# Rolling three quarters of a hand-scheduled attention loop into a loop on the chip

## The chip, the cores and the metric

The kernel runs on one core of one Trainium2 chip. The metric is the device time of one execution in microseconds (us). A core has a matrix engine (PE, whose weight loads are shown apart as PEld), a vector engine (DVE), an activation engine (ACT), a general engine (POOL), and SP, which issues transfers. Each engine has a sequencer of its own that reads its own stream of instructions; engines meet at semaphores.

## What is computed

Two sequences of 1024 positions with 128 features are layer-normed; an RWKV block and an attention block with low-rank experts read the result, and both are added to the input:

```python
x = L0_attn_x                      # (2, 1024, 128)
xn = _layernorm(x, axis=-1)
x = x + _L0_attn_ref(xn, ...) + _L0_ffn_ref(xn, ...)
# _L0_attn_ref (RWKV): scan over T of max/exp/log per channel, then a gated 128-512-128 MLP
# _L0_ffn_ref (attention): 16 heads of 8 features, weights main + 2 of 8 low-rank experts
attn = jax.nn.softmax(jnp.einsum('bhsd,bhtd->bhst', q, k), axis=-1)
ctx = jnp.einsum('bhst,bhtd->bhsd', attn, v)
```

## The kernel before

The program is written engine by engine, without a scheduler: each `@block` function emits one engine's instructions in the order in which that engine runs them, and every dependence is a `wait_ge` on a semaphore.

A first part (norms, gates, projections) ends at about 105 us. The main part works on the 32 heads as 16 pairs (`PAIRS`), each in 8 steps (`KEY_TILES`): 128 steps. Four sets of buffers (`SETS`) are used in turn, so the schedule repeats every four pairs, 32 steps. In the same 32 steps one quarter of the RWKV block is done (`branch`, `product`).

One step holds, on PE, four fills (L1122: a first 128x512 product of two bf16 operands, needed only for the row maxima, into one of three PSUM banks), eight score products (L1204) and four value products (L1215, f32, each two passes). DVE takes the maximum of each fill (`tensor_reduce`, L1018), which frees the bank: a fill waits on `a_read`, a reduction on `a_ready`. ACT takes the exponentials (`exps`, L835) and frees the score banks through `b_read`. Once a pair PE transposes the maxima of the next (L1116), DVE copies them (L1013), POOL splits them in three bf16 parts (`split_max`, L595 to L601), SP copies these with six transfers into a row block that the scores need (`place_max`, L426), and PE waits for them at the head of the next pair (`max_in`).

What sets the order is `program`, which all five engines call with their own `head` (step 0 of a pair), `rest` (steps 1 to 7) and `tail`. `p` is the pair, `j` its place among the four sets and `it` the quarter. The helpers take `p` and `it` as plain numbers or as values that an engine computes while it runs; with plain numbers every awaited count is a constant, and every address of a transfer too. Before, all 16 pairs are written out with plain numbers.

Of the kernel before, what the change touches and what calls it, by code (L numbers as in the profile page):

```python
# [12 lines left out]
PAIRS = B * HEADS // 2  # L13
# [17 lines left out]
SETS = 4  # L31
# [18 lines left out]
def build(nc, x, cols, mats, rows, gw1, gb1, gw2, gb2, out):  # L50
# [4 lines left out]
    with ctx:  # L55
# [325 lines left out]
        def program(eng, head, rest, tail):  # L381


            head(0, 0, 0)
            for p in range(PAIRS):
                rest(p, p % SETS, p // SETS)
                if p + 1 < PAIRS:
                    head(p + 1, (p + 1) % SETS, (p + 1) // SETS)
            tail()
# [10 lines left out]
        def _(sp):  # L400
# [101 lines left out]
            def tail():  # L502
# [7 lines left out]
                sp.wait_ge(out_done, 16 * CHUNKS)  # L510

            program(sp, head, rest, tail)


# [3 lines left out]
        def _(pool):  # L518
# [165 lines left out]
            def rest(p, j, it):  # L684
                for step in range(1, KEY_TILES):
                    branch(j * KEY_TILES + step, it)
                    if step == SPLIT_STEP and (not isinstance(p, int) or p + 1 < PAIRS):
                        split_max(p + 1, (j + 1) % SETS, it, j + 1)

            program(pool, head, rest, lambda: None)  # L690


# [3 lines left out]
        def _(act):  # L696
# [157 lines left out]
            def tail():  # L854
                copy_ctx(PAIRS - 1, SETS - 1, (PAIRS - 1) // 2)

                for n in range(CHUNKS):
# [3 lines left out]
                    a.activation(den_T[:, n, :], den_T[:, n, :], ACT.Exp, scale=-1.0).then_inc(den_step, 1)  # L861

            program(act, head, rest, tail)


# [444 lines left out]
```

## Time and profile before

| | us |
|---|---|
| median of 3 runs | 511.81 |
| lowest, highest | 511.38, 513.66 |
| the profiled execution's own time | 511.81 |
| its span, first to last instruction | 510.1 |

The profiled execution took the median time; 1.7 us of it lie outside the span. The span is about 105 us of preparation, four repeats of the 32 steps, of 97.6 us each, and some 15 us of output. A matmul's end is modelled in such a profile, so a busy PE is not PE at its peak. Waits and register work of a sequencer are not counted as busy; a name with q (PEldq, DVEq, SPq) is a record of the sequencer.

### The profile page before, as it was taken

How to read it: one execution, taken by the hardware profiler on the slowest of the kernel's cores; microseconds unless marked ns; L12 is line 12 of the kernel's file. 1: busy time of each engine (PE TensorE's matmuls, PEld its weight loads, DVE VectorE, ACT ScalarE, POOL GpSimd, SP SyncE). 2: the span in 40 equal slices, each digit the busy share in tenths (PEclk: the TensorE clock that was granted, in tenths of full speed). 3: DMA queues.
4: the chain of work that ended last, by engine and by line, in shares of the span. 5: the costliest groups of instructions: out<-in, count | busy, mean ns of one | idle time of the engine just before them, and what ended most of it. 6: DMA issues, size and time to landing. Idle time of an engine off the chain costs nothing.

```text
span 510.1 us, 8216 instructions
## 1 busy us (share of the span) xinstructions
PE 446.7 (88%) x3134; PEld 140.5 (28%) x3134; DVE 399.3 (78%) x668; ACT 355.0 (70%) x452; POOL 183.8 (36%) x215
## 2 busy tenths in 40 slices
PE   4429549989999999999999999999999999999994
PEld 3115212222222222222222322222233222222243
DVE  1688959979998887999988779999876999980023
ACT  2865202237897885779978746898885778979951
POOL 9264920203165423121842313146412131654200
PEclk9858959959999999999999999999999999999998
DMA  6001426110203020202021102112020112010305
GB/s 217 0 1 48 132 74 199 23 30 2 70 7 73 13 61 19 57 12 63 28 48 47 28 26 50 47 29 67 9 71 6 56 18 50 2 28 2 104 22 165
DMA packets 51676, 25.54 MB, mean 50 GB/s; under 512 B 37428, under 2 KB 41652, under 8 KB 51636
## 3 DMA queue, kind: packets, MB, share of 16 engines
q1 hardware_dynamic: 51104, 24.85, 18.0%
q8 instruction: 25, 0.41, 0.3%
q10 hardware_dynamic: 532, 0.16, 0.2%
q14 instruction: 15, 0.12, 0.1%
HBM read 14.31 MB, written 9.44 MB: 47 GB/s over the span
## 4 chain that ended last, share of the span: by engine, by line
PE 56%; DVE 24%; ACT 12%; DMA 5%; issue 2%; SPq 2%; DVEq 0%; ACTq 0%
PE banks L1215 17%; DVE neg_half L1018 14%; PE banks L1204 12%; PE banks L1122 12%; PE banks L1177 8%; ACT probs L835 8%; DVE run L976 3%; PE banks L1131 2%; PE banks L1143 2%; DMA k_main<-k_dram 1%; DMA x_sb<-in_x_dram 1%; ACT qk_f L794 1%; DMA parts<-ctx_dram 1%; ACT qk_f L792 1%; DVE parts L952 1%
## 5 line engine op out<-in xcount | busy, mean ns | idle before, releaser
L1018 DVE TENSOR_REDUCE neg_half<-banks 128x1 f32<-128x512 f32 x512 | 319.2, 683 | 33.1 <-PE banks L1122 32.0
L835 ACT ACTIVATE probs<-banks 128x1024 f32<-128x1024 f32 x256 | 247.8, 1022 | 67.6 <-PE banks L1204 65.0
L1122 PE MATMUL banks<-k_main,q_main 64*128 64x512 bf16 x512 | 120.9, 390 | 25.0 <-DVE neg_half L1018 12.5
L1215 PE MATMUL banks<-probs,v_op 128*32 128x512 f32 x1024 | 137.2, 608 | 0.4 <-ACT probs L835 0.4
L1204 PE MATMUL banks<-q_main,k_main 64*128 64x512 bf16 x512 | 101.7, 384 | 4.9 <-ACT probs L835 3.7
L1204 PE MATMUL banks<-q_tail,k_tail 35*128 35x512 bf16 x512 | 101.2, 382 | 0.0
L1122 PEld LDWEIGHTS banks<-k_main,q_main 64*128 64x128 bf16 x512 | 36.0, 94 | 181.8 <-DVE neg_half L1018 149.6
L1204 PEld LDWEIGHTS banks<-q_main,k_main 64*128 64x128 bf16 x512 | 26.2, 96 | 44.9 <-ACT probs L835 32.0
L1204 PEld LDWEIGHTS banks<-q_tail,k_tail 35*128 35x128 bf16 x512 | 26.8, 96 | 23.6 <-issue 1.5
L999 DVE TENSOR_TENSOR rec<-banks,parts 128x512 f32<-128x512 f32 x4 | 2.8, 691 | 37.8 <-PE banks L1177 37.8
L595 POOL TENSOR_TENSOR max_parts<-max_rows,zero_rows 16x128 bf16<-16x128 f32 x16 | 11.2, 700 | 55.4 <-DVE max_rows L1013 55.4
L674 POOL TENSOR_TENSOR qk_f<-qk_f 128x512 f32<-128x512 f32 x12 | 12.5, 1038 | 49.8 <-ACT qk_f L820 49.8
L1215 PEld LDWEIGHTS banks<-probs,v_op 128*32 128x32 f32 x1024 | 20.2, 108 | 33.4 <-issue 30.3
L628 POOL TENSOR_TENSOR xc<-run 128x512 f32<-128x512 f32 x4 | 4.2, 1038 | 49.6 <-DVE run L976 49.6
L1177 PE MATMUL banks<-xc,mat_sb 128*32 128x512 f32 x160 | 20.8, 592 | 0.0
L633 POOL TENSOR_TENSOR qk_f<-qk_f 128x512 f32<-128x512 f32 x4 | 5.1, 1278 | 41.7 <-ACT qk_f L788 41.7
L773 ACT ACTIVATE sq<-banks 128x512 f32<-128x512 f32 x4 | 2.4, 597 | 23.5 <-PE banks L1131 23.5
L1143 PE MATMUL banks<-hT,u_s 128*128 128x512 f32 x24 | 14.0, 668 | 0.0
L1131 PE MATMUL banks<-hT,u_s 128*128 128x512 f32 x24 | 14.0, 668 | 0.0
L637 POOL TENSOR_TENSOR hT<-qk_f,parts 128x512 f32<-128x512 f32 x4 | 5.1, 1270 | 18.7 <-ACT qk_f L794 18.7
L820 ACT ACTIVATE qk_f<-banks 128x512 f32<-128x512 f32 x12 | 7.2, 600 | 5.7 <-PE banks L1177 5.7
L1177 PE MATMUL banks<-qk_f,mat_sb 128*32 128x512 f32 x96 | 11.0, 592 | 0.0
(163 smaller groups left out, 444.8 us busy)
## 6 DMA issues: line engine op xcount, KB each, us to landing
ctx_dram<-ctx_sb SPq DMA_DIRECT2D x16, 256.0 KB, 2.0
q_main<-q_dram SPq DMA_DIRECT2D x32, 96.0 KB
k_main<-k_dram SPq DMA_DIRECT2D x32, 96.0 KB
k_dram<-parts SPq DMA_DIRECT2D x10, 256.0 KB, 3.8
parts<-ctx_dram SPq DMA_DIRECT2D x8, 256.0 KB, 3.9
mat_sb<-in_mats_dram SPq DMA_DIRECT2D x2, 768.0 KB, 9.2
q_dram<-parts SPq DMA_DIRECT2D x6, 256.0 KB, 3.3
q_tail<-max_parts SPq DMA_DIRECT2D x96, 2.0 KB
```

The costliest lines, as they stand in the source:

```text
L595: g.tensor_tensor(m0, rows_, zero_rows[:, :], ALU.add).then_inc(max_part, 1)
L674: g.tensor_tensor(kk[i][:, :, :], kk[i][:, :, :], kk[i][:, :, :], ALU.mult).then_inc(kk_ready, 1)
L820: a.activation(flat(kk[i]), product_bank(f"ck{i}"), ACT.Relu).then_inc(relu_ready, 1)
L835: a.activation(probs[:, (2 * step + h) % 4, :, :], banks[:, 2 * h:2 * h + 2, :], ACT.Exp).then_inc(b_read, 1)
L976: v.tensor_tensor_scan(out_[:, b, 1:], c0[:, b, :], data1, out_[:, b, 0:1], op0, op1).then_inc(done, 1)
L1018: v.tensor_reduce(neg_half[:, s, u:u + 1], src, axis=AX.X, op=ALU.max, negate=True).then_inc(a_read, 1)
L1122: mm(dst, q_main[HALF * e:HALF * (e + 1), s, P * c:P * c + P], k_main[HALF * e:HALF * (e + 1), s, CHUNK * h:CHUNK * h + CHUNK], start=True ...
L1131: mm(project_bank(m), w_mix[:, i, 1, :], hT[:, n // 2, at:at + CHUNK], start=False, stop=True).then_inc(kvr_ps, 1)
L1143: mm(project_bank(m), w_mix[:, i, 0, :], hT[:, n // 2, at:at + CHUNK], start=True, stop=False)
L1177: last = mm(dst[g:g + 32, :], weights[:, g:g + 32], moving, start=start, stop=stop)
L1204: last = mm(bank(2 * h + e), k_rows[HALF * e:HALF * e + used, s, P * step:P * step + P], q_rows[HALF * e:HALF * e + used, s, CHUNK * h:CHU ...
L1215: last = mm(banks[g:g + 32, PV_BANK, :], v_op[:, s % 2, step, e, :], probs[:, (2 * step + h) % 4, e, :], start=(step == 0), stop=(step == ...
```

## The change

The first 12 pairs are no longer written out. `Fori` is a loop on the chip: every engine gets one body of four pairs (32 steps), runs it three times, and counts in a register. The last four pairs stay written out. No work on data is added, removed or reordered.

```diff
             head(0, 0, 0)
-            for p in range(PAIRS):
+            with eng.Fori(0, PAIRS // SETS - 1) as it:
+                for j in range(SETS):
+                    rest(it * SETS + j, j, it)
+                    head(it * SETS + j + 1, (j + 1) % SETS, it + (j + 1) // SETS)
+            for p in range(PAIRS - SETS, PAIRS):
                 rest(p, p % SETS, p // SETS)
                 if p + 1 < PAIRS:
                     head(p + 1, (p + 1) % SETS, (p + 1) // SETS)
```

Inside the body `p` and `it` are values in registers, and so are the counts that are waited for. The lines below show what that adds. Line numbers of the changed kernel are higher by four behind `program`. REGISTER_ALU is one register operation, ISA a bundle of two to five; both are run by the sequencer.

PE, the second step of a pair (fills, scores, fills, values); before:

```order
92 L1122 MATMUL banks<-k_main,q_main 128x512 [waits a_read] x2
93 L1204 MATMUL banks<-q_main,k_main 128x512 [waits b_read]
94 L1204 MATMUL banks<-q_main,k_main 128x512
95 L1204 MATMUL banks<-q_tail,k_tail 128x512 x2
96 L1204 MATMUL banks<-q_main,k_main 128x512 [waits b_read]
97 L1204 MATMUL banks<-q_main,k_main 128x512
98 L1204 MATMUL banks<-q_tail,k_tail 128x512 x2
99 L1122 MATMUL banks<-k_main,q_main 128x512 [waits a_read] x2
100 L1215 MATMUL banks<-probs,v_op 32x512 [waits b_read]
101 L1215 MATMUL banks<-probs,v_op 32x512 x3
```

and the same place on PE in the changed kernel, up to the second half of the scores:

```order
103 L376 REGISTER_ALU
104 L1126 MATMUL banks<-k_main,q_main 128x512 [waits a_read]
105 L376 REGISTER_ALU
106 L1126 MATMUL banks<-k_main,q_main 128x512 [waits a_read]
107 L1205 REGISTER_ALU
108 L1208 MATMUL banks<-q_main,k_main 128x512 [waits b_read]
109 L1208 MATMUL banks<-q_main,k_main 128x512
110 L1208 MATMUL banks<-q_tail,k_tail 128x512 x2
111 L1205 REGISTER_ALU
112 L1208 MATMUL banks<-q_main,k_main 128x512 [waits b_read]
```

Ahead of each fill, and of each half of the scores, stands a register operation that makes the awaited count: six in a plain step.

PE at the head of a pair, where the scores wait for the row maxima and the loads; before:

```order
788 L1122 MATMUL banks<-k_main,q_main 128x512 [waits a_read] x2
789 L1204 MATMUL banks<-q_main,k_main 128x512 [waits b_read,max_in0,tail_in0]
790 L1204 MATMUL banks<-q_main,k_main 128x512
791 L1204 MATMUL banks<-q_tail,k_tail 128x512 x2
792 L1204 MATMUL banks<-q_main,k_main 128x512 [waits b_read]
```

the same head on PE in the changed kernel, the last one of the body:

```order
679 L1126 MATMUL banks<-k_main,q_main 128x512 [waits a_read]
680 L370 REGISTER_ALU
681 L1126 MATMUL banks<-k_main,q_main 128x512 [waits a_read]
682 L1231 ISA [waits tail_in0]
683 L1205 ISA [waits max_in0]
684 L1208 MATMUL banks<-q_main,k_main 128x512 [waits b_read]
```

and PE a few rows on, at the end of the body in the changed kernel:

```order
691 L1126 MATMUL banks<-k_main,q_main 128x512 [waits a_read] x2
692 L1215 REGISTER_ALU
693 L1219 MATMUL banks<-probs,v_op 32x512 [waits b_read]
694 L1219 MATMUL banks<-probs,v_op 32x512 x3
695 L385 REGISTER_ALU
696 L385 COMPARE_AND_BRANCH
```

The waits for the loads of the next pair now sit on two register bundles in a row, and behind the values of that head the sequencer adds one to its counter, compares and jumps back.

DVE, around the first scan of a quarter; before:

```order
67 L1018 TENSOR_REDUCE neg_half<-banks 128x1 [waits a_ready] x4
68 L1022 TENSOR_REDUCE neg_max<-neg_half 128x16 [waits a_read]
69 L1018 TENSOR_REDUCE neg_half<-banks 128x1 [waits a_ready] x4
70 L1013 COPY max_rows<-banks 16x128 [waits a_ready,max_parts_ready]
71 L1018 TENSOR_REDUCE neg_half<-banks 128x1 [waits a_ready] x8
```

and on DVE in the changed kernel, the first four of these reductions:

```order
85 L1021 REGISTER_ALU
86 L1022 TENSOR_REDUCE neg_half<-banks 128x1 [waits a_ready]
87 L1021 REGISTER_ALU
88 L1022 TENSOR_REDUCE neg_half<-banks 128x1 [waits a_ready]
89 L1021 REGISTER_ALU
90 L1022 TENSOR_REDUCE neg_half<-banks 128x1 [waits a_ready]
91 L1021 REGISTER_ALU
92 L1022 TENSOR_REDUCE neg_half<-banks 128x1 [waits a_ready]
93 L1026 TENSOR_REDUCE neg_max<-neg_half 128x16 [waits a_read]
94 L1021 ISA
```

Each reduction has a register operation of its own ahead of it.

## Rows read from the trace of the kernel before

**Rows 1.** The page: span, busy time (share) of each engine, granted clock in 40 slices.
```profile
span 510.1 us, 8216 instructions
PE 446.7 (88%) x3134; PEld 140.5 (28%) x3134; DVE 399.3 (78%) x668; ACT 355.0 (70%) x452; POOL 183.8 (36%) x215
...
PEclk9858959959999999999999999999999999999998
```

**Rows 2.** Busy time by stretch: length, each engine's busy us (instructions), clock, DMA share.
```profile
201.00:298.50 97.50, 93.36 (x732) 26.92 (x732) 86.45 (x146) 77.52 (x94) 34.63 (x43) 1.00 0.16 39
298.50:396.00 97.50, 93.36 (x732) 26.90 (x732) 86.44 (x146) 77.52 (x94) 34.60 (x43) 1.00 0.16 39
```

**Rows 3.** The chain that ended last, in order of time: start, length, what.
```profile
105.07 1.71 PE banks L1204 x8
...
213.35 1.30 DVE run L976 x2
...
303.54 0.87 PE banks L1204 x8
304.41 0.22 PE banks L1122 x2
304.63 0.99 PE banks L1215 x8
305.62 0.32 PE banks L1122 x2
...
308.48 2.47 DVE neg_half L1018 x4
310.95 1.30 DVE run L976 x2
```

**Rows 4.** The page's groups: busy, mean ns of one, idle time before and its releaser.
```profile
L1018 DVE TENSOR_REDUCE neg_half<-banks 128x1 f32<-128x512 f32 x512 | 319.2, 683 | 33.1 <-PE banks L1122 32.0
```

**Rows 5.** Timeline of a plain step: start, length, what, idle before it.
```profile
305.98 4.97 DVE L1018 TENSOR_REDUCE neg_half<-banks 128x1 f32<-128x512 f32 x8 [0.15 <-PE banks L1122]
...
308.05 0.39 PE L1122 MATMUL banks<-k_main,q_main 64*128 64x512 bf16 x2
...
309.21 0.09 PEld L1122 LDWEIGHTS banks<-k_main,q_main 64*128 64x128 bf16 x1 [0.19 <-DVE neg_half L1018]
309.53 0.16 PEld L1215 LDWEIGHTS banks<-probs,v_op 128*32 128x32 f32 x8 [0.23 <-issue]
...
310.53 0.39 PE L1122 MATMUL banks<-k_main,q_main 64*128 64x512 bf16 x2
```

**Rows 6.** PE's sequencer at two waits, and the first product behind: count, ns, starts.
```profile
L1211 PEldq EVENT_SEMAPHORE  x1: 51/51/51, 181.2 to 181.2; - x1
L1195 PEldq EVENT_SEMAPHORE  x1: 51/51/51, 181.4 to 181.4; - x1
L1177 PEld LDWEIGHTS banks<-xc,mat_sb x8: 110/110/110, 182.0 to 182.5; 128*32 128x32 f32 x8
```

**Rows 7.** DVE: its sequencer's waits, and four small instructions in a row.
```profile
L1012 DVEq EVENT_SEMAPHORE  x15: 21/21/21, 121.2 to 459.7; - x15
L924 DVE TENSOR_SCALAR sg<-gcol,col_sb x4: 222/223/229, 34.9 to 35.3; 128x2 f32<-128x2 f32 x4
```

**Rows 8.** Fetches of instructions: queue, packets, MB, share of 16 engines; the whole run.
```profile
q8 instruction: 25, 0.41, 0.3%
...
q14 instruction: 15, 0.12, 0.1%
```

**Rows 9.** The same of one fetch each: from 109.5 to 113.5, from 96 to 104 us.
```profile
q8 instruction: 1, 0.02, 2.0%
q14 instruction: 1, 0.01, 0.4%
```

**Rows 10.** The way of the maxima, third pair of a quarter, and PE's wait for them.
```profile
343.06 4.10 SPq L426 DMA_DIRECT2D q_tail<-max_parts  x6
L1201 PEldq EVENT_SEMAPHORE  x1: 168/168/168, 348.1 to 348.1; - x1
```

**Rows 11.** Issues of the page: KB each, median us to landing; SP's waits, 298 to 396.
```profile
ctx_dram<-ctx_sb SPq DMA_DIRECT2D x16, 256.0 KB, 2.0
SPq L426 <- POOL max_parts L601: 38.6, 4, 10.3
SPq L438 <- ACT ctx_sb L841: 13.3, 4, 6.1
```

## The prediction

> **What bounds the kernel now.** I read the page's shares first, then the busy time by stretch, the chain that ended last, and one step in the timeline. PE is busy 88% of the span and DVE 78% [rows 1], but the two tables of a repeat say it better: of 97.5 us PE is busy 93.36, DVE 86.45, ACT 77.52 and POOL 34.6, at the full granted clock, and two repeats agree to 0.02 us [rows 2]. The same piece of the chain returns 97.60 us later (213.35 and 310.95) [rows 3]. So the main part is a strictly periodic exchange, 3.05 us a step on average and 2.48 in a plain one (308.05 to 310.53) [rows 5]. In that plain step neither engine has room: DVE runs eight reductions in 4.97 us, each 683 ns long but begun 0.61 us after the one before ((4.97 - 0.68) / 7), since the end of one overlaps the start of the next [rows 4, 5], and PE's values follow its fills without a hole except 0.19 us in which the fourth fill waits for DVE [rows 5]. The chain changes between the two [rows 3]. Anything that delays a PE or a DVE instruction in a step therefore counts; anything that only a sequencer does ahead of time does not. The question is which of the two the new instructions are.
>
> **The change, part by part.** Data work is the same and in the same order, as the order of instructions shows; so it is the sequencers' work that is costed. The changed program has 186 register operations and 17 bundles in PE's body, 128 and 8 in DVE's, 70 and 9 in ACT's, 14 and 16 in POOL's loop, 2 and 56 in SP's, each run three times, two jumps back on every engine, and a jump into the loop.
>
> *Register work inside a step.* The trace has no register operation in the main part; the nearest record is a sequencer's semaphore wait, 51 ns on PE [rows 6] and 21 ns on DVE [rows 7]. Priced at that and put wholly on the path, PE's are 203 x 3 x 51 ns = 31 us: the upper bound. The lower bound is 0, and a gain is excluded, because nothing that was there is left out. What decides is how far a sequencer runs ahead. At 181.2 us PE's sequencer handled the wait ahead of the values (L1211), at 181.4 the wait of the product behind them (L1195), and that product's weights were first loaded at 182.0 [rows 6]. Between the two waits it passed 16 instructions (8 loads, 8 matmuls) in about 0.2 us, at most some 12 ns each, and it stood 0.6 us ahead of the array. A plain step has 40 such instructions (732 + 732 in 32 steps, products included, is 46 on average [rows 2]): 40 x 12 ns = 0.5 us, and six register operations of 51 ns add 0.3. That is 0.8 us of sequencer time in 2.48. On DVE four small instructions start within 0.4 us [rows 7], so 0.15 us covers one, dispatch and work; a reduction plus a register operation needs at most 0.3 of the 0.61 us between reductions. Each register operation stands ahead of its own wait, so it runs while the engine still waits for, or works on, what comes before. I take 0 for PE, DVE and ACT.
>
> *Heads of pairs.* Here the sequencer is held by waits on the bundles themselves: `tail_in` and `max_in`, then the scores. Before, this was one wait of 51 ns. Two more sequencer instructions at 51 ns are 0.10 us; part is covered by the two fills just issued, which keep the array for 0.2 us, but the bundles have several operations each, so I count it in full: 12 x 0.10 = 1.2 us. Bounds 0 and 3.6 (0.3 us a head, six waits' worth).
>
> *The way of the maxima.* POOL splits, SP places with six issues in 4.10 us, and in the third pair of a quarter PE's wait for them lasts 168 ns instead of 51: this way has no slack there [rows 10]. POOL gets two bundles and two more operations in it and SP one. At 51 ns for four of them: 0.2 us, three times, 0.6 us. In the other pairs the wait is 51 ns and nothing shows. SP's other additions (14 bundles a pair) are hidden: it waits 38.6 + 13.3 us of a repeat [rows 11].
>
> *The jumps back.* A body is not small. From the page, 25 packets of 0.41 MB brought PE's stream of 6,391 instructions (3,134 matmuls, 3,134 loads, 123 waits), 64 bytes each and 256 to a packet [rows 1, 8]. PE's body, 1,464 of them plus 226 waits and register operations, is 108 KB, over six packets; DVE's 284 are 18 KB, over two of its 8 KB packets [rows 2, 8]. If the start of the body is no longer held when an engine jumps, it must be fetched: a packet took 2.0% of 16 engines over 4 us, 1.3 us, for PE and 0.4% over 8 us, 0.5 us, for the others [rows 9]. Issue and landing come on top; the shortest transfer of the page lands after 2.0 us [rows 11], which I take for one fetch. PE reads its jump once the head's values are issued, at about 304.4, and the next fills start at 305.6 [rows 3]: 1.2 us are covered, 0.8 are not. DVE has the rest of a reduction, 0.6 us, as cover, so 1.4 are not. The engines jump at nearly the same point and wait side by side, so I count 1.0 us a jump, between the two: 2 x 1.0 = 2.0 us. Bounds: 0 (the body is still held), and 5 us a jump (two packets in turn, the engines one behind the other, and after the hole the array at half clock for a while: eight score products took 1.71 us at 105 us, where the array was cold, and 0.87 later [rows 3]).
>
> The Trainium skill, page Runtime: NRT & Kernel Launch, section Instruction fetch mechanics, says that a taken branch to a target outside the window of held pages forces a fetch before execution goes on. By it the stall is certain for a body of several pages. No row before shows a taken branch in the main part, so the trace neither supports nor refutes it.
>
> **Sum.** 511.8 + 0 + 1.2 + 0.6 + 2.0 = 515.6 us. The profiled execution, on whose span the sum stands, took 511.81, the median.
>
> **Rivals.**
> *All hidden (not slower).* Three waits for maxima absorb their tenths, the head of the body is still held or the fetch is done ahead, and the register work is free. Time 511.8, with at most the 0.6 us of the maxima, 512.4. For it: the sequencer's lead [rows 6] and cover of 0.6 to 1.2 us at each jump. Against it: the lead is lost wherever the sequencer is held by an unsatisfied wait. It holds if a fetch costs under 1.2 us on PE and 0.6 on DVE.
> *A wait on a register is dearer than one on a constant.* If it keeps DVE from overlapping a reduction's end with the next start, reductions come 0.68 us apart instead of 0.61 [rows 4, 5]. Then a plain step needs 4 x 0.68 = 2.73 us instead of 2.48: 0.25 x 96 = 24 us, 536. A milder form: PE's second fill, which starts together with the first on the other half of the array, comes one register operation (51 ns) later and the stagger is carried to the values: 0.05 x 96 = 4.9 us more, 520.5. For these: the exchange has no slack, and any latency in it shows 96 times. Against: the wait itself is the same kind of compare, and the timeline has fills staggered by DVE that cost PE nothing later.
> *Register work wholly exposed on PE:* 511.8 + 31 + 4 = 547. Against it the 12 ns an instruction.
> *The loop does not do what it says:* excluded by the order of instructions, one body on each engine.
>
> **How the numbers follow.** Within 0.5% of 511.8 is 509.3 to 514.4, about what a measurement of this kernel can tell from no change. The forecast's own case, 514.4 to 519, gets 0.40; all hidden 0.28; the dearer wait in one of its forms (519 to 545) 0.25; wholly exposed 0.04; faster 0.03, for an effect of fewer fetches that no row suggests. Slower is 0.40 + 0.25 + 0.04 = 0.69. The range runs from 510.8, under the unchanged time by its scatter, to 533, which leaves out the dearest quarter of the dear cases: about 0.12 above and 0.04 below.
>
> **What the profile of the changed kernel would show.** If right: plain steps still 2.48 us; reductions still 0.61 us apart; the repeats longer than 97.6 us by 0.6 us, and two holes of 1 to 2 us on PE and DVE, about 98 us apart from about 205 us on, at their step 0 to step 1 border, with an instruction packet landing at their end; the fourth repeat, which stays written out, as before. If reductions stand 0.68 us apart in the loop and 0.61 behind it, the dearer wait is the cause. If PE shows idle time put down to issue in each step, it is its sequencer. I would be wrong if a repeat grew by more than 3 us, or if no hole stood at the jumps.

## The result, and the profile after it

| | before | after |
|---|---|---|
| median of the runs (lowest to highest) | 512.74 us (511.38 to 514.92, 4 runs) | 526.53 us (524.68 to 528.95, 4 runs) |
| ratio, 95% interval | 1 | 1.0268 (1.0208 to 1.0327) |
| profiled execution, time and span | 511.81, 510.1 | 529.61, 527.9 |
| mean granted clock of TensorE | 0.953 | 0.937 |

The loop made the kernel slower by 13.8 us. In the changed kernel every line behind the loop stands four lines lower: L1018 is now L1022, L1122 is L1126, L1204 is L1208, L1215 is L1219. The loop's own line is L385.

The page of the changed kernel, its parts that answer to [rows 1, 4, 8], and the shares of the chain:

```profile
span 527.9 us, 9862 instructions
PE 454.0 (86%) x3134; PEld 142.1 (27%) x3134; DVE 402.2 (76%) x668; ACT 355.2 (67%) x452; POOL 183.9 (35%) x215
...
PEclk9959859969999999799999997999999999999996
...
q8 instruction: 32, 0.52, 0.4%
...
q14 instruction: 11, 0.09, 0.1%
...
PE 57%; DVE 18%; ACT 9%; issue 7%; DMA 5%; SPq 2%; DVEq 0%; POOL 0%; ACTq 0%; POOLq 0%
...
L1022 DVE TENSOR_REDUCE neg_half<-banks 128x1 f32<-128x512 f32 x512 | 319.7, 683 | 45.3 <-PE banks L1126 44.5
```

The data work is the same in number. A reduction of VectorE still lasts 683 ns, but its wait for TensorE's fills grew from 33.1 to 45.3 us. The row of the granted clock has two sevens, in the slices from 211 and from 317 us on, where before it had nines. And q8, the queue that brings TensorE's instructions, fetched 32 packets where it had fetched 25, though the program is shorter by almost half. That count of packets is the key to the case; more on it below.

The branches on the loop's line, one group for each engine, and TensorE's counting step ahead of them (the other records of the line are left out), with count, ns (least, median, most), first and last start:

```profile
L385 POOLq COMPARE_BRANCH  x3: 40/45/45, 198.1 to 407.0; - x3
L385 PEldq ALU_OP  x3: 32/32/32, 209.7 to 418.5; - x3
L385 PEldq COMPARE_BRANCH  x3: 82/3687/3768, 209.8 to 418.6; - x3
L385 DVEq COMPARE_BRANCH  x3: 50/62/67, 210.6 to 419.4; - x3
L385 ACTq COMPARE_BRANCH  x3: 40/45/54, 211.6 to 420.5; - x3
L385 SPq COMPARE_BRANCH  x3: 40/45/54, 212.8 to 421.7; - x3
```

TensorE's two branches back last 3.69 us (at 209.8) and 3.77 us (at 314.4); its exit, at 418.6, lasts 82 ns. No branch of another engine lasts over 67 ns. The timeline of TensorE around the first branch shows what the array does meanwhile (start, length, what, idle before it):

```profile
209.98 0.39 PE L1126 MATMUL banks<-k_main,q_main 64*128 64x512 bf16 x2
210.29 1.06 PE L1219 MATMUL banks<-probs,v_op 128*32 128x512 f32 x8
213.65 0.51 PE L1126 MATMUL banks<-k_main,q_main 64*128 64x512 bf16 x2 [2.29 <-issue]
...
216.92 0.71 PE L1126 MATMUL banks<-k_main,q_main 64*128 64x512 bf16 x2 [1.90 <-issue]
217.56 1.93 PE L1219 MATMUL banks<-probs,v_op 128*32 128x512 f32 x8
```

The sequencer reads the branch at 209.8, 1.5 us before the array has finished what it was given. It is free again at 213.5, so the array stands still for 2.29 us. It then gets ten fills and scores, and stands still again for 1.90 us. Both holes are put down to issue, which is time in which the engine waited for nothing that the profile shows. Behind the second hole the same eight value products take 1.93 us instead of 1.06. The busy time by stretch says why (length, busy us of each engine, clock, DMA share, GB/s):

```profile
213.00:216.00 3.00, 1.38 (x10) 0.72 (x11) 1.29 (x2) 1.38 (x2) 0.00 (x0) 0.97 0.31 107
216.00:219.00 3.00, 2.08 (x10) 0.30 (x9) 1.29 (x2) 0.56 (x1) 0.00 (x0) 0.50 0.22 71
219.00:222.00 3.00, 3.00 (x16) 0.74 (x12) 1.29 (x2) 1.07 (x2) 0.00 (x0) 0.50 0.30 36
222.00:225.00 3.00, 2.81 (x21) 0.70 (x19) 2.79 (x5) 1.67 (x2) 0.12 (x1) 0.90 0.07 5
```

The granted clock falls to 0.50, 1.2 GHz, while the array stands idle for the second time, stays there for some 7 us, and is back at the full 2.4 GHz within the last of these stretches. VectorE gets two instructions in each of the first three and five in the last.

The second branch has two holes as well:

```profile
318.35 0.72 PE L1126 MATMUL banks<-k_main,q_main 64*128 64x512 bf16 x2 [2.38 <-issue]
...
321.38 0.71 PE L1126 MATMUL banks<-k_main,q_main 64*128 64x512 bf16 x2 [0.60 <-issue]
```

Here the clock has fallen by the end of the first hole. The ten products behind it run at half speed, and so, it seems, they cover most of the second stop.

The time adds up. From the first branch back to the second lie 104.6 us, from there to the exit 104.2, where the same work took 97.6 in the kernel before [rows 3]: 13.6 of the 13.8 us. The profiled run is 3 us above the median of its kernel. Its first scan starts at 118.8 us, where that of the kernel before starts at 115.7, so about as much was lost ahead of the loop; that the other executions did not lose it there is likely, but no trace of them shows it.

### The profile page after: what moved, and what is told of

The parts are those of the page before. It is cut to its first block, busy times and chain, and to the rows that moved or that the text cites. A ratio compares the mean times of both kernels' runs of the same rounds, so it can differ in the third digit from the quotient of the medians.

```text
span 527.9 us, 9862 instructions
## 1 busy us (share of the span) xinstructions
PE 454.0 (86%) x3134; PEld 142.1 (27%) x3134; DVE 402.2 (76%) x668; ACT 355.2 (67%) x452; POOL 183.9 (35%) x215
## 4 chain that ended last, share of the span: by engine, by line
PE 57%; DVE 18%; ACT 9%; issue 7%; DMA 5%; SPq 2%; DVEq 0%; POOL 0%; ACTq 0%; POOLq 0%
PE banks L1219 16%; PE banks L1208 14%; PE banks L1126 12%; DVE neg_half L1022 9%; PE banks L1181 7%; ACT probs L839 6%; DVE run L980 2%; PE banks L1147 2%; PE banks L1135 2%; DMA k_main<-k_dram 1%; DMA x_sb<-in_x_dram 1%; PE banks L1075 1%; ACT qk_f L796 1%; DMA parts<-ctx_dram 1%; PE banks L1267 1%
## 5 line engine op out<-in xcount | busy, mean ns | idle before, releaser
L1022 DVE TENSOR_REDUCE neg_half<-banks 128x1 f32<-128x512 f32 x512 | 319.7, 683 | 45.3 <-PE banks L1126 44.5
L1126 PE MATMUL banks<-k_main,q_main 64*128 64x512 bf16 x512 | 122.0, 395 | 34.2 <-DVE neg_half L1022 12.6
L1219 PE MATMUL banks<-probs,v_op 128*32 128x512 f32 x1024 | 139.2, 616 | 0.4 <-ACT probs L839 0.4
L1208 PE MATMUL banks<-q_main,k_main 64*128 64x512 bf16 x512 | 102.4, 389 | 5.3 <-ACT probs L839 3.7
L1208 PE MATMUL banks<-q_tail,k_tail 35*128 35x512 bf16 x512 | 101.9, 387 | 0.0
L1126 PEld LDWEIGHTS banks<-k_main,q_main 64*128 64x128 bf16 x512 | 35.9, 94 | 193.5 <-DVE neg_half L1022 143.9
L1208 PEld LDWEIGHTS banks<-q_main,k_main 64*128 64x128 bf16 x512 | 26.1, 96 | 46.7 <-ACT probs L839 32.2
L1208 PEld LDWEIGHTS banks<-q_tail,k_tail 35*128 35x128 bf16 x512 | 26.8, 97 | 22.9 <-issue 2.5
L1219 PEld LDWEIGHTS banks<-probs,v_op 128*32 128x32 f32 x1024 | 20.3, 108 | 34.7 <-issue 30.7
```

Source lines behind the costliest of these rows:

```text
L1022: v.tensor_reduce(neg_half[:, s, u:u + 1], src, axis=AX.X, op=ALU.max, negate=True).then_inc(a_read, 1)
L1126: mm(dst, q_main[HALF * e:HALF * (e + 1), s, P * c:P * c + P], k_main[HALF * e:HALF * (e + 1), s, CHUNK * h:CHUNK * h + CHUNK], start=True ...
L1208: last = mm(bank(2 * h + e), k_rows[HALF * e:HALF * e + used, s, P * step:P * step + P], q_rows[HALF * e:HALF * e + used, s, CHUNK * h:CHU ...
L1219: last = mm(banks[g:g + 32, PV_BANK, :], v_op[:, s % 2, step, e, :], probs[:, (2 * step + h) % 4, e, :], start=(step == 0), stop=(step == ...
```

## The experiments

Three theories stood at the start. T1: the time goes to TensorE's two branches back, that is to fetching instructions. T2: it goes to register arithmetic and to waits on registers. T3: the loop of every engine costs its share. Each run below is made from the changed kernel, and each median stands beside that of the kernel before on the same chip.

### The loop on TensorE alone, and on all but TensorE

```diff
-            with eng.Fori(0, PAIRS // SETS - 1) as it:
+            rolled = eng.engine != mybir.EngineType.PE     # pe_flat; == in pe_loop
+            if rolled:
+              with eng.Fori(0, PAIRS // SETS - 1) as it:
...
-            for p in range(PAIRS - SETS, PAIRS):
+            for p in range(PAIRS - SETS if rolled else 0, PAIRS):
```

> TensorE's program is written out for all 16 pairs as before the change; VectorE, ScalarE, GpSimd and SyncE keep the loop. If the cost is TensorE's two jumps back (T1), this is 512 to 514 us, the three repeats last 97.6 to 98.3 us by the first scans, and no branch of the four other engines lasts over 0.1 us. If it is the waits on registers of VectorE and ScalarE (T2), most of the change's 13.8 us stays: 522 to 526 us. If every engine's loop costs its share (T3), about 518 to 522 us.

> Only TensorE keeps the loop; the four other engines are written out. T1: 524 to 526 us, the two repeats with a jump back longer by 6 to 7 us each than the 97.6 us of before, the third by under 1 us. T2 (waits on registers off TensorE): 512 to 515 us. T3: 516 to 520 us.

With TensorE written out, 514.97 us against 514.22, ratio 1.002 (0.9994 to 1.0047). With the loop on TensorE alone, 525.26 us, ratio 1.0243 (1.0191 to 1.0295), with two branches of 3.38 and 3.80 us. T1 stands, T2 off TensorE and T3 fall. In the first of the two, the same first scan returns every 97.78 us instead of 97.60: that is the price of the other four engines' loops, 0.2 us a repeat.

### Announcing the branch, or moving the body

T1 can be taken a step further: is the fetch needed at all? One run adds an instruction at the top of TensorE's body that announces the branch at its end. The other pads the program ahead of the body, so that it begins a packet of 256 instructions.

```diff
-            with eng.Fori(0, PAIRS // SETS - 1) as it:
+            with nc.Fori(0, PAIRS // SETS - 1, engines=[eng.engine],
+                         hint_back_edge=(eng.engine == mybir.EngineType.PE)) as it:       # pe_hint
...
+                         head_slot={eng.engine: 0} if eng.engine == mybir.EngineType.PE else None) as it:   # pe_align
```

> The changed kernel with an instruction at the top of TensorE's loop body that announces the branch back ahead of time. T1: the stop at the jump is a fetch that begins only when the branch is decided, so if the announcement starts that fetch early, TensorE's branch back lasts 0.1 to 0.5 us in place of 3.7 us, and the time falls by 4 to 10 us, to 516 to 522 us. If the announcement has no effect on a body of this size, the branch stays at 3.7 us and the time at 526 us. T2: 526 us either way, also where the branch becomes short.

> The changed kernel with padding ahead of TensorE's loop, so that its body begins at the start of a 16 KB packet of the instruction queue and not near the end of one. T1 in its finer form (two packets are fetched one after the other because the body begins late in its packet): one of the two holes after each jump is gone, each jump costs 2 to 4 us less, and the time is 519 to 523 us. If the second hole has another cause, it stays and the time is 526 us. T2: 526 us.

514.30 us, ratio 1.0006 (0.9987 to 1.0026), and 514.06, ratio 0.9995 (0.997 to 1.0021). Each took away the whole loss, more than either was expected to. The aligned kernel's branch (four, since the padding is jumped over at 107.7) and its instruction packets:

```profile
L385 PEldq COMPARE_BRANCH  x4: 76/235/312, 107.7 to 404.4; - x4
```

```profile
q8 instruction: 14, 0.23, 0.2%
```

The kernel with the announcement has the same 14 packets and branches of 243 and 262 ns. So 14 packets are what TensorE's program fetches when nothing is fetched twice, and the 18 more that the changed kernel fetched are two times nine: each branch back had the body fetched again, all of its eight packets, and one more. In these two runs, no packet came on q8 between 211 and 311 us; in the changed kernel, eight did. My finer form of T1 (two packets in turn because the body begins late) explained the second hole but not this.

These two runs also settle T2 on TensorE. The aligned kernel does all register work of the change, 558 operations on TensorE among it, and takes no longer than the kernel before. Two of its repeats by stretch, from first scan to first scan, to be read against [rows 2]:

```profile
215.66:313.46 97.80, 93.43 (x736) 26.86 (x732) 86.57 (x147) 77.65 (x93) 34.63 (x42) 1.00 0.15 38
313.46:411.23 97.77, 93.40 (x736) 26.84 (x732) 86.56 (x146) 77.65 (x93) 34.63 (x42) 1.00 0.15 39
```

97.8 us, so everything but the fetching costs 0.2 us a repeat, and nearly all of that is there with TensorE written out.

### Where the body stands in its packet

T4, formed on this: TensorE holds eight packets. Entering one has the next fetched, even past the end of the loop. Where the body's packets and that next one are nine, the newest throws out the oldest, which is the start of the body, and the branch back has to fetch in sequence what it throws out again a little later. The body has about 1,691 instructions (1,464 matmuls and loads, 186 register operations, 17 bundles, 23 waits, the branch), 6.6 packets: eight and the next if it begins late, seven and the next if it begins early. One number decides it, the start.

```diff
+                         head_slot={eng.engine: 64} if eng.engine == mybir.EngineType.PE else None) as it:   # 64, 128, 160, 208
```

> The body of TensorE's loop starts at place 64 of its 256-instruction packet. T4, formed after the first four runs: TensorE holds eight packets; each packet entered has the next one fetched, past the loop's end too; where the body's packets and that next one are nine, the first of the body is thrown out and every jump back fetches the whole body again. The body has about 1,691 instructions, 64 + 1,691 = 1,755 is under 7 x 256 = 1,792, so seven packets and one more fit: 14 packets fetched in the whole run, branches of 0.1 to 0.4 us, 512 to 515 us. If instead only a body that begins a packet is spared (or the padding itself helped), some 32 packets, branches of 3.7 us and 521 to 526 us.

> The same with the body at place 128. T4: 128 + 1,691 = 1,819 is over 1,792, so the body lies in eight packets, the ninth is fetched, and each jump back fetches again: some 30 to 32 packets, two branches of 3.6 to 3.8 us. The 128 instructions behind the jump then cover the next packet's fetch, so there is one hole per jump and not two, and the time is 516 to 521 us. If padding or the explicit placing as such is what helped, this is 512 to 515 us with 14 packets.

> The body of TensorE's loop starts at place 160 of its packet. By the counted records a body that starts at 128 passes the end of its seventh packet by only some 17 to 27 instructions, too few for the ninth packet's fetch to begin before the jump. From 160 it passes by 49 to 59, some 3 us. T4: the ninth is fetched, it throws out the body's first, so 30 to 32 packets in the run, two branches of 3.4 to 3.8 us; 96 instructions (some 6 us) stand behind the jump before the next packet is needed, so no second hole; 518 to 522 us. If placing as such helps (T6), 512 to 515 us and 14 packets.

> The body starts at place 208, about where the changed kernel has it (at 181 or later). T4: 32 packets, two branches of 3.4 to 3.8 us, and behind each, after at most 48 instructions (some 3 us), a shorter second hole or none; 520 to 526 us. T6: 512 to 515 us and 14 packets.

| start | body ends at (7 packets: 1,792) | packets on q8 | the two branches, us | median, us | ratio (95%) |
|---|---|---|---|---|---|
| 0 | 1,691 | 14 | 0.25, 0.23 | 514.06 | 0.9995 (0.997 to 1.0021) |
| 64 | 1,755 | 14 | 0.24, 0.22 | 514.24 | 1.002 (0.9981 to 1.0059) |
| 128 | 1,819 | 14 | 0.24, 0.21 | 513.67 | 1.0009 (0.997 to 1.0048) |
| 160 | 1,851 | 33 | 3.86, 3.34 | 520.54 | 1.0151 (1.0122 to 1.018) |
| 208 | 1,899 | 33 | 3.83, 3.69 | 523.39 | 1.0215 (1.0175 to 1.0256) |

The queue and the loop's line of the kernel that starts at 128, and then of the one that starts at 160:

```profile
q8 instruction: 14, 0.23, 0.2%
...
L385 PEldq COMPARE_BRANCH  x4: 76/222/309, 108.3 to 405.0; - x4
```

```profile
q8 instruction: 33, 0.54, 0.4%
...
L385 PEldq COMPARE_BRANCH  x4: 83/1826/3856, 106.3 to 409.2; - x4
```

Moving the start by 32 instructions turns a loss of 1.5% into none. (The 33 packets are one more than I had counted.) The run at 128 missed its expectation: by the count it needs the eighth packet, for 27 instructions. I had its step at the wrong place; the run itself only says that the switch lies between 128 and 160. That the branch was reached before the ninth packet's fetch began (27 instructions last some 1.6 us at 256 in 15) was argued afterwards, and no run was made for it. The trace of 160 leaves it open: there the ninth packet's fetch starts at 205.2 us, 2.3 us ahead of the branch, and 32 instructions less, some 1.9 us, would still leave it 0.4 us ahead.

Above the switch the loss goes on growing with the start: 6.7 us at 160, 9.5 at 208, 13.8 in the changed kernel. Where that one starts can be counted: at both of its branches 26 records of TensorE and its sequencer lie between the first stop and the second, so the body begins at about place 230 (256 - 26). The same count at 208 gives 48, as it should. A body that begins late leaves few instructions behind the branch, so the next packet is wanted before it has come. At 160 and 208 the array has one hole per branch; the changed kernel has two at each.

The kernel at 160 also prices the clock. The rows of its two branches (timeline, then busy time by stretch):

```profile
211.59 0.50 PE L1127 MATMUL banks<-k_main,q_main 64*128 64x512 bf16 x2 [2.46 <-issue]
...
311.41 0.51 PE L1127 MATMUL banks<-k_main,q_main 64*128 64x512 bf16 x2 [1.88 <-issue]
```

```profile
213.00:216.00 3.00, 3.00 (x26) 0.91 (x28) 2.96 (x6) 2.53 (x4) 0.00 (x0) 1.00 0.20 64
...
313.00:316.00 3.00, 3.00 (x15) 0.64 (x16) 1.73 (x4) 1.33 (x2) 0.00 (x0) 0.50 0.24 66
```

After the longer hole the clock stayed at 1.00, and that repeat took 100.36 us from scan to scan, 2.6 more than 97.8: the hole and nothing else. After the shorter one it fell to 0.50 for some 3 us (3.4 in the record of the clock), and the repeat took 101.30: 3.5 more. So half clock for 3 us cost about 3.5 - 2.6 + (2.46 - 1.88) = 1.5 us, about half of the time that it lasted. What decides whether it falls, these runs don't tell: the longer hole did not bring it about.

### One pass

```diff
-            with eng.Fori(0, PAIRS // SETS - 1) as it:
+            with eng.Fori(0, 1) as it:
...
-            for p in range(PAIRS - SETS, PAIRS):
+            for p in range(SETS, PAIRS):
```

> All engines run the loop's body once, then twelve pairs are written out: the register arithmetic and the waits on registers of 32 steps stay, no jump back is taken. T1 and T4: 512 to 515 us, the first quarter from scan to scan 97.6 to 98.4 us. T2 (register work on the path): the first quarter is longer by 1 to 5 us than the others.

512.77 us against 513.24, ratio 0.9995 (0.9959 to 1.0031). It tells less than it was meant to: in a loop of a single pass the index is a constant, so the trace holds one register operation on TensorE and not 186, and the run says only that a branch that is not taken costs nothing (89 ns). The registers were settled by the aligned kernel above.

### The same by itself: bodies of plain increments

To see the rule without the kernel around it, loops of three passes were put behind the last work of the kernel before, every body at the start of a packet.

```diff
+            for size, hint in ((1700, False), (1900, False), (1900, True), (2150, True)):       # TensorE
+                with nc.Fori(0, 3, engines=[pe.engine], hint_back_edge=hint, head_slot={pe.engine: 0}):
+                    for _ in range(size):
+                        pe.nop().then_inc(spare_pe, 1)
...
+            for size, hint in ((240, False), (500, False), (750, False), (1000, False), (1300, False)):   # VectorE
```

> The kernel before, with loops of three passes over bodies of plain semaphore increments behind its last work on TensorE and behind the last context work on VectorE, each body starting a packet; so about 1.2 ms are added and the time is not to be compared. TensorE: 1,700 increments (7 packets and one more), 1,900 (8 and one more), 1,900 with the announcement, 2,150 with it. T4: the branches back of the first and the third last under 0.4 us, those of the second and the fourth over 2 us, and the packets fetched tell the same (each repeat of the second and the fourth fetches its whole body again). VectorE: 240, 500, 750, 1,000 and 1,300 increments; if it holds two packets (T5), all from 500 on stop for 2 us or more at each branch; if it holds eight as TensorE does, none does.

TensorE's two branches back of each size, in four stretches of the trace in the order of the sizes:

```profile
L1275 PEldq COMPARE_BRANCH  x2: 208/220/232, 768.7 to 1028.8; - x2
...
L1275 PEldq COMPARE_BRANCH  x2: 3512/3604/3697, 1581.5 to 1877.3; - x2
...
L1275 PEldq COMPARE_BRANCH  x2: 226/238/251, 2466.8 to 2758.8; - x2
...
L1275 PEldq COMPARE_BRANCH  x2: 344/353/362, 3387.0 to 3719.3; - x2
```

Packets on q8 in the second pass of the size 1,900 (1582 to 1877 us). The second pass of 2,150 with the announcement (3387 to 3719 us) has nine as well; those of 1,700, and of 1,900 with the announcement, have none:

```profile
q8 instruction: 9, 0.15, 0.2%
```

1,700 instructions are seven packets and stay; 1,900 are eight, and with the ninth fetched ahead every branch fetches all nine. The ninth shows in the first pass: its fetch starts at 1567.8 us, 13.7 us ahead of the first branch back. With the announcement the same 1,900 stay. That is T4 without the kernel. The fourth size missed its expectation, and teaches most: the body of 2,150 (nine packets) was fetched again in each pass, as expected, but its branches lasted 0.35 us and not 2. The announcement does two things: it keeps a body of eight packets, and where the body is too long to keep, it has the start fetched before the branch. The fetches bear this out. Behind an unannounced branch two packets come within 5 us (1582.5 and 1585.9 us). Behind the announced one of 2,150 comes one (3388.3), and the one before it started at 3373.0, 14 us ahead of the branch. With 1,900 announced, no fetch starts in the last packet at all. One reading covers both, though no run was made for it: in the last packet of an announced body, the packet fetched ahead is the start of the loop and not the one that follows in the program.

VectorE's branches last 47 to 74 ns at every size. Its stop stands behind the branch, at the first increment. The end of a pass of 240 increments, and of one of 500:

```profile
L1057 DVEq COMPARE_BRANCH  x1: 67/67/67, 554.6 to 554.6; - x1
L1057 DVEq EVENT_SEMAPHORE  x1: 21/21/21, 554.9 to 554.9; - x1
```

```profile
L1057 DVEq COMPARE_BRANCH  x1: 63/63/63, 676.0 to 676.0; - x1
L1057 DVEq EVENT_SEMAPHORE  x1: 21/21/21, 678.8 to 678.8; - x1
```

0.3 us from branch to increment at 240 (two packets of 128), 2.8 and 2.9 us in the two passes of 500 (four), and 2.7 to 3.0 us at all longer ones. So VectorE fits the same rule with less room: it kept two packets and the next, and did not keep four and the next. T5 was right in that all sizes from 500 on stop; what lies between 240 and 500 was not tried. In the changed kernel its 284 instructions stayed: the next record behind its branch comes after 0.3 us, and q14 had 11 packets, fewer than the 15 of [rows 8].

## Why the prediction was right or wrong

*What bounds the kernel: right.* The exchange of TensorE and VectorE has no slack. What TensorE lost at its branches came out of the whole kernel almost in full, 13.6 of 13.8 us.

*Register work in the steps: right.* Zero was forecast between bounds of 0 and 31 us. An operation lasts 32 ns on TensorE and 40 on VectorE, under the 51 ns the bound used, and all are hidden: reductions still follow each other in 0.61 us (in the changed kernel, eight of them in one row):

```profile
285.82 4.97 DVE L1022 TENSOR_REDUCE neg_half<-banks 128x1 f32<-128x512 f32 x8 [0.86 <-PE banks L1126]
```

*Heads of pairs and the way of the maxima: too dear.* 1.2 + 0.6 us were summed; the aligned kernel's repeats say 3 x 0.19 = 0.6 us for both. The share of the maxima stood up in kind: with the four other engines in the loop, TensorE's wait for them in the third pair rose from 171, 179 and 168 ns in the three repeats to 434, 231 and 228. The heads' bundles, at 0.10 us each on TensorE, are what did not show: with TensorE written out, and so without them, a repeat is just as long (97.78 us).

*The jumps back: the step that failed.* The prediction put them at 1.0 us each, as "one fetch" of 2.0 us less 1.2 and 0.6 us of cover, on all engines side by side. Measured, they are 104.6 - 97.8 = 6.8 and 104.2 - 97.8 = 6.4 us. In four ways the term was mis-sized:

- The price of a fetch. The shortest data transfer, 2.0 us, stood in for it. An unannounced branch back that has to fetch takes 3.3 to 3.9 us on TensorE in every run here, and 2.7 to 3.0 us on VectorE.
- The number. The prediction counted one packet, and kept two in turn for the bound. The changed kernel waited for two at each branch.
- The clock. It was only in the bound too. It fell at both branches, for some 7 us each time. The first one's holes (2.29 + 1.90 = 4.2 us) leave 2.6 of the 6.8 us to it and to getting back into step, the second one's (2.38 + 0.60 = 3.0 us) leave 3.4 of the 6.4.
- The engines. The hole was put down to all of them; it was TensorE's alone, and VectorE's idle time there is its wait for fills.

Even the bound of 5 us a jump, which had all of it, was too low. The cover of 1.2 us on TensorE was about right: its sequencer reads the branch 1.5 us before the array is done.

*"I would be wrong if a repeat grew by more than 3 us": against the 97.6 us of before, two grew by 7.0 and 6.6.* The time fell inside the range, by way of the rivals' share of it: 526.5 us lies between the forecast's own case (514.4 to 519) and the dear ones. But no rival was this one. The dearer waits, which held a chance of 0.25 for 519 to 545 us, did not take place; the time was theirs and the mechanism was not. That the range held the time is luck: it was wide for dangers that did not come, and by the prediction's own sign its price of the jumps was wrong. The holes did stand where the prediction put them, at the border of step 0 and step 1 from about 205 us on.

*The rival "all hidden" was nearer than it looked.* It had "the head of the body is still held" as its first condition. With the body at place 128 of its packet or earlier that is what happens, and the time is that of before.

*The rule of the Trainium skill.* On the rows of the loop's line: TensorE's branch back over a body of 1,691 instructions lasted 0.21 to 0.26 us where its packets were held, and 3.3 to 3.9 where they were not. The Trainium skill's page Runtime: NRT & Kernel Launch, section Instruction fetch mechanics, gives TensorE 128 KiB of instruction memory, refilled in blocks of 16 KiB, which is the eight packets that the runs found. It also says that a taken branch outside "the current 2-page window" forces a fetch, and by that the prediction called the stall certain. The measurement decides: for TensorE it is not a window of two packets, but everything still in the eight.

## What to carry to other kernels

Before a long program is rolled into a loop, count the instructions of the body on each engine, and where it begins in its packet: on TensorE, eight packets of 256 instructions were held, one of them taken by the packet fetched ahead. The branch of a body that fits lasted about 0.2 us and was hidden here; a body that does not fit is fetched again in every pass, and on the engine that bounds the kernel this cost 2.6 to 6.8 us each time. If it just does not fit, pad it to the start of a packet or announce the branch, and look for it first in the number of packets on the instruction queue: a loop that fetches more packets than the written-out program did has thrown out its own beginning.

## What the runs showed of the hardware that I had not expected

- A program with fewer instructions fetched more of them: 32 packets after, 25 before, 14 with the body aligned.
- The time depends on where code stands: from 128 to 160 in its packet, the same loop goes from 513.7 to 520.5 us.
- The announcement of a branch helps twice: it kept eight packets that without it were thrown out, and a branch lasted 0.35 us where nine had to be fetched again.
- The two engines show the same stop at different places: TensorE in the branch's own record (3.7 us), VectorE behind a branch of 63 ns (2.7 to 3.0 us).
- A hole of 1.88 us on TensorE was followed by half clock, one of 2.46 us in the same run was not.
